# One more head from gathered rows to a dense sum in an audio tower with a product-key layer

### What does this kernel compute?

```python
q = (x @ Wq).reshape(b, n, HEADS, DIM) * DIM ** (-0.5)          # 8 heads of 64
kv_scores, indices = _pk(x, Wq_pk, pk_keys)  # top 16 of the sums of two sides' top 16; softmax of them
ind = indices + offsets[None, None, :, None]                    # 64 * 64 rows for each head
k = jnp.einsum('bnhk,bnhkd->bnhd', kv_scores, keys_table[ind])
v = jnp.einsum('bnhk,bnhkd->bnhd', kv_scores, values_table[ind])
sim = jnp.where(causal, jnp.einsum('bihd,bjhd->bhij', q, k), neg)
out = jnp.einsum('bhij,bjhd->bihd', jax.nn.softmax(sim, axis=-1), v)
```

### What does the change do?

Three heads are summed densely and five gathered (`HG = 5`). Per element that makes 240 gathers for 288, 15 gathered sums for 18, and 96 chunks for 64. The ring of gathered rows holds five halves for four. The table of the dense heads comes in loads of one chunk (64 KB), four in the ring, instead of two chunks (128 KB), four in the ring. The split of the scores into three bfloat16 parts holds the low part of the first side once, where it had a copy for each of the four quarters of the other side; the transposes take it from there by two spans. Several tiles share space: `xT_mid` with `xpad`, `spread_i` and `shifted` with `scratch`, `outb` with `xn_moe`, `gates2` with `logits`.

```diff
-HG = 6
+HG = 5
-RING = 4
+RING = 5
-GROUP, TABS = 2, 4
+GROUP, TABS = 1, 4
-PER = {"act_filled": 256, "act_drained": 274, ...
+PER = {"act_filled": 293, "act_drained": 308, ...
...
-        xpad = sb("xpad", [C, T_IN + 4])
+        xpad_mid = sb("xpad_mid", [128, T_IN + 4])
+        xpad = xpad_mid[0:C, :]
...
-        xT_mid = sb("xT_mid", [C, T])
+        xT_mid = xpad_mid[C:2 * C, 0:T]
...
-        top_key = sb("top_key", [TP, 2 * HG, TOPK])
+        top_key = sb("top_key", [TP, 2 * HG, TOPK], F16)
...
+        spread_i = scratch[:, 0:HG * OCT * TOPK].rearrange("p (h r k) -> p h r k", h=HG, r=OCT)
...
-        X = sb("X", [128, HD // 2, 2, T])
+        X = sb("X", [128, HD, T])
...
-        shifted = sb("shifted", [TP, QUAD, NKEYS])
-        split = sb("split", [TP, NT, HD, 5, 128], BF16)
+        shifted = scratch[:, 0:2 * QUAD * NKEYS].bitcast(F32).rearrange("p (g i) -> p g i", g=QUAD)
+        split = sb("split", [TP, NT, HD, 6 * NKEYS], BF16)
...
-        gates2 = sb("gates2", [TP, NT, NEXP])
+        gates2 = logits
...
-        outb = sb("outb", [TP, NT, C])
+        outb = xn_moe
...
                 for hd in range(HD):
                     for part in range(5):
-                        n = 128 if part == 0 else PARTS
                         b = bank("act")
-                        for i in range(NT):
-                            ins = pe.matmul(b[0:n, columns(i)], split[:, i, hd, part, 0:n], identb[0:TP, 0:TP],
-                                            start=True, stop=True)
+                        first = 3 * NKEYS + 48 * (part - 1)
+                        spans = [(0, 0, 128)] if part == 0 else [(0, 2 * NKEYS, NKEYS), (NKEYS, first, 48)]
+                        for p, lo, n in spans:
+                            for i in range(NT):
+                                ins = pe.matmul(b[p:p + n, columns(i)], split[:, i, hd, lo:lo + n], identb[0:TP, 0:TP],
+                                                start=True, stop=True)
                         at["open"].append(full("act", ins))
...
-                high0 = split[:, tile, heads, 0, 0:NKEYS]
-                mid0 = split[:, tile, heads, 0, NKEYS:]
-                low0 = split[:, tile, heads, 1:, 0:NKEYS]
-                high1, mid1, low1 = (split[:, tile, heads, 1:, lo:lo + 16] for lo in (NKEYS, NKEYS + 16, NKEYS + 32))
+                high0, mid0, low0 = (split[:, tile, heads, lo:lo + NKEYS] for lo in (0, NKEYS, 2 * NKEYS))
+                by_quarter = split[:, tile, heads, 3 * NKEYS:].rearrange("p h (q r i) -> p h q r i", q=4, r=3)
+                high1, mid1, low1 = (by_quarter[:, :, :, r, :] for r in range(3))
...
-                step(dve.tensor_tensor(low0, side[:, 0].unsqueeze(2).broadcast_to([TP, n, 4, NKEYS]),
-                                       mid0.unsqueeze(2).broadcast_to([TP, n, 4, NKEYS]), ALU.subtract))
+                step(dve.tensor_tensor(low0, side[:, 0], mid0, ALU.subtract))
...
             def experts():
+                stored = t.n.get("out_ready", 0)
+                dve.wait_ge(out_stored, (t.value("out_ready", stored) + 1) * 16)
                 layer_norm(h_back, xn_moe)
```

More of the change, by code:

```diff
@@ L52 @@
 F_SLOTS, TAYLOR_SLOTS, EXPERT_SLOTS, CONV_SLOTS, A_SLOTS, SCORE_SLOTS, SPARE_SLOTS = 28, 10, 12, 8, 30, 2, 40
-PER = {"act_filled": 256, "act_drained": 274, "dve_filled": 36, "max_ready": 48, "xn_ready": 4, "var_ready": 7, "std_ready": 7,
+PER = {"act_filled": 293, "act_drained": 308, "dve_filled": 36, "max_ready": 48, "xn_ready": 4, "var_ready": 7, "std_ready": 7,
        "o_ready": 6, "taps_done": 1, "conv_ready": 2, "exp_in": 1, "exp_out": 1, "kexp_in": 3, "kexp_out": 3,
@@ L210, in build @@
         spread_w = sb("spread_w", [128, 2, OCT, TOPK])
-        spread_i = sb("spread_i", [TP, HG, OCT, TOPK], F16)
         gmark = sb("gmark", [TP, NT, HD, 2 * NKEYS], BF16)
@@ L222, in build @@
         Keys_t = fold[:, GROUPS * C:GROUPS * (C + NKEYS)].rearrange("p (n c) -> p n c", c=NKEYS)
-        X = sb("X", [128, HD // 2, 2, T])
+        X = sb("X", [128, HD, T])
         KV = sb("KV", [TP, 2, NT, HG * E])
         pair_of = sb("pair_of", [128, 128], BF16)
-        call16 = sb("call16", [PARTS, 16])
         part_of = sb("part_of", [PARTS, 8, 2, NKEYS], BF16)
@@ L267, in build @@
         Y = moe
-        outb = sb("outb", [TP, NT, C])
+        outb = xn_moe
+        call16 = outb[0:PARTS, 0, 0:16]
         act_bank = [ctx.enter_context(nc.psum_tensor(f"act_bank{i}", [128, 512], F32)) for i in range(ACT_BANKS)]
@@ L740, in ffn_attention @@
                 drained(base["act_drained"])
-                for g in range(HG // 2):
+                for lo in range(0, HG * E, 128):
                     b = bank("act")
+                    n = min(128, HG * E - lo)
                     for i in range(NT):
-                        ins = pe.transpose(b[:, columns(i)], KV[:, 0, i, g * 128:(g + 1) * 128], ident[0:TP, 0:TP])
+                        ins = pe.transpose(b[0:n, columns(i)], KV[:, 0, i, lo:lo + n], ident[0:TP, 0:TP])
                     full("act", ins)
@@ L747, in ffn_attention @@
                     b = bank("act")
-                    p = 64 * (1 - hd % 2)
+                    p = 64 * (1 - (HG + hd) % 2)
                     for i in range(NT):
-                        ins = pe.transpose(b[0:TP, i * E:(i + 1) * E], X[p:p + E, hd // 2, hd % 2, columns(i)],
+                        ins = pe.transpose(b[0:TP, i * E:(i + 1) * E], X[p:p + E, hd, columns(i)],
                                            ident[p:p + E, p:p + E])
@@ L1043, in ffn_attention @@
                 for hd in range(HD):
-                    p = 64 * (hd % 2)
-                    act.activation(KT[p:p + E, (HG + hd) // 2, :], X[p:p + E, hd // 2, hd % 2, :],
+                    p = 64 * ((HG + hd) % 2)
+                    act.activation(KT[p:p + E, (HG + hd) // 2, :], X[p:p + E, hd, :],
                                    ACT.Copy).then_inc(sems["keys_moved"], 1)
                 t.raised("keys_moved", HD + 1)
-                for g in range(HG // 2):
-                    copy_out(KT[:, g, :], take()[:, 0:T])
+                for lo in range(0, HG * E, 128):
+                    n = min(128, HG * E - lo)
+                    copy_out(KT[0:n, lo // 128, :], take()[0:n, 0:T])
                 for hd in range(HD):
@@ L1195, in head_out @@
                     dve.wait_ge(sems["keys_moved"], t.value("keys_moved", t.n["keys_moved"]))
-                dve.tensor_tensor(X[:, hd // 2, hd % 2, :], acc_bank[:, 0:T], scale_all[:, :],
+                dve.tensor_tensor(X[:, hd, :], acc_bank[:, 0:T], scale_all[:, :],
                                   ALU.mult).then_inc(sems["acc_drained"], 1)
@@ L1713, in experts @@
                 after()
-                stored = t.n.get("out_ready", 0)
-                dve.wait_ge(out_stored, (t.value("out_ready", stored) + 1) * 16)
                 step(dve.tensor_tensor(outb[:, :, :], h_back[:, :, :], moe[:, :, :], ALU.add))
```

### What did one profiled run look like?

One profiled execution on the slowest core, in us unless ns is written; L12 is line 12 of the kernel. 1 busy time (PEld: TensorE's weight loads), 2 busy tenths in 40 slices (PEclk: granted clock), 3 DMA queues, 4 the chain that ended last, 5 costly groups with the idle time before them and its releaser, 6 DMA issues.

```text
span 7270.6 us, 117350 instructions
## 1 busy us (share of the span) xinstructions
PE 4714.8 (65%) x29424; PEld 3242.7 (45%) x29424; DVE 3919.3 (54%) x17836; ACT 2257.2 (31%) x5754; POOL 4531.9 (62%) x4647
## 2 busy tenths in 40 slices
PE   3546766667676766666667666766766667675656
PEld 2324544445444444444445344444544445353435
DVE  4754664545556564664545555564664555555222
ACT  2213333232333323333232332323333233331322
POOL 1277666666765666666666765666666666766771
PEclk7667777787777877778787787878778787787776
DMA  0022222122221212222122221212222122222220
GB/s 20 18 62 61 55 56 55 52 55 54 59 56 50 58 50 59 55 54 56 51 56 54 58 57 50 57 52 59 55 54 56 50 56 55 59 57 60 64 64 12
DMA packets 235468, 385.04 MB, mean 53 GB/s; under 512 B 92561, under 2 KB 159698, under 8 KB 234773
## 3 DMA queue, kind: packets, MB, share of 16 engines
q0 software_dynamic: 147456, 302.28, 16.4%
q1 hardware_dynamic: 83022, 72.79, 3.4%
q10 hardware_dynamic: 4296, 1.74, 0.1%
HBM read 374.95 MB, written 1.54 MB: 52 GB/s over the span
## 4 chain that ended last, share of the span: by engine, by line
PE 39%; DVE 28%; POOL 13%; issue 13%; ACT 4%; DMA 1%; DVEq 1%; ACTq 0%; POOLq 0%
POOL rows L448 13%; PE acc_bank L571 4%; PE act_bank L608 4%; PE dve_bank L830 3%; PE act_bank L649 3%; DVE Wt L1187 3%; DVE top_at L1254 3%; PE act_bank L696 3%; PE act_bank L818 2%; PE dve_bank L668 2%; PE act_bank L659 2%; DVE top L1249 2%; DVE negmax L1483 2%; PE dve_bank L687 2%; PE act_bank L541 2%
## 5 line engine op out<-in xcount | busy, mean ns | idle before, releaser
L448 POOL DMA_INDIRECT rows<-in_kv_table,index x4608 | 4517.0, 980 | 2583.7 <-issue 1353.5
L571 PE MATMUL acc_bank<-Wt,table 128*128 128x375 f32 x2048 | 1044.6, 599 | 327.8 <-DVE Wt L1187 258.8
L1187 DVE SCALAR_TENSOR_TENSOR Wt<-d_bank,expS 128x375 f32<-128x375 f32 x1024 | 557.6, 546 | 1259.3 <-PE d_bank L551 735.6
L608 PE MATMUL act_bank<-rows,octet_w 128*32 128x128 f32 x9216 | 430.7, 338 | 713.7 <-DMA rows<-in_kv_table,index 599.7
L989 ACT ACTIVATE probs<-act_bank,negmax 125x125 f32<-125x125 f32 (+2 forms) x768 | 360.5, 469 | 1421.6 <-DVE negmax L1483 1372.5
L1483 DVE TENSOR_REDUCE negmax<-act_bank 125x1 f32<-125x125 f32 (+2 forms) x768 | 316.0, 412 | 837.4 <-PE act_bank L651 804.3
L902 ACT ACTIVATE expS<-act_bank 128x375 f32<-128x375 f32 x1024 | 490.8, 483 | 834.1 <-PE act_bank L542 828.4
L608 PEld LDWEIGHTS act_bank<-rows,octet_w 128*32 128x32 f32 x9216 | 310.8, 134 | 846.9 <-issue 842.0
L649 PE MATMUL act_bank<-keys_hidden,QT 128*125 128x125 f32 (+2 forms) x1536 | 568.6, 457 | 169.1 <-ACT probs L989 135.5
L571 PEld LDWEIGHTS acc_bank<-Wt,table 128*128 128x128 f32 x2048 | 442.2, 235 | 465.3 <-issue 427.4
L659 PE MATMUL act_bank<-ident,probs 125*125 125x125 f32 x1536 | 388.3, 339 | 246.6 <-ACT probsT L902 213.3
(11 more groups left out here) (285 smaller groups left out, 7995.1 us busy)
## 6 DMA issues: line engine op xcount, KB each, us to landing
rows<-in_kv_table,index POOLq DMA_INDIRECT x4608
table<-in_dense_table SPq DMA_DIRECT2D x516, 128.0 KB
xpad<-in_x SPq DMA_DIRECT2D x16, 187.5 KB, 3.5
out<-outb SPq DMA_DIRECT2D x16, 93.8 KB
W<-in_w ACTq DMA_DIRECT2D x2, 512.0 KB
Wq<-in_wq ACTq DMA_DIRECT2D x1, 128.0 KB
Wk<-in_wk ACTq DMA_DIRECT2D x1, 128.0 KB
Wv<-in_wv ACTq DMA_DIRECT2D x1, 128.0 KB
```

The costliest lines, as they stand in the source:

```text
L448: pool.indirect_dma_start(rows[:, n % RING, k, :], None, kv_table, bass.IndirectOffsetOnAxis(index[:, tile, at:at + 1], 0)).then_inc(lande ...
L571: pe.matmul(acc_bank[:, 0:T], table[:, at["tab"], c % GROUP, :], Wt[:, c % W_RING, :], start=(l == 0), stop=(l == CHUNKS - 1)).then_inc(se ...
L608: ins = pe.matmul(b[p:p + 32, 0:2 * E], octet_w[:, n % 2, o // 4, 32 * (o % 4):32 * (o % 4 + 1)], rows[:, got % RING, k, :], start=(o % 4 ...
L1187: dve.scalar_tensor_tensor(Wt[:, c % W_RING, :], d_bank[c % D_BANKS][:, 0:T], TOPK + 0.5, expS[:, c % E_RING, :], ALU.is_gt, ALU.mult).the ...
```

### How fast was the old version?

| | |
|---|---|
| time, median of 3 | 7272.14 us (7269.9 to 7273.03) |
| profiled execution | 7273.57 us, span 7270.6 us |
| PE busy | 4714.8 us (65%) |
| PEld busy | 3242.7 us (45%) |
| DVE busy | 3919.3 us (54%) |
| ACT busy | 2257.2 us (31%) |
| POOL busy | 4531.9 us (62%) |
| chain that ended last | PE 39%, DVE 28%, POOL 13%, issue 13%, ACT 4% |
| mean granted clock of TensorE | 0.768 |

### Did it help?

Change in run time: -1.2%.

| | before | after |
|---|---|---|
| time, median | 7272.11 us | 7180.52 us (7175.39 to 7189.21) |
| ratio to before | | 0.9876, interval 0.9859 to 0.9893 |
| span of the profiled execution | 7270.6 us | 7173.6 us |

What follows compares the result with a forecast made beforehand. It took GpSimd's gathers and TensorE to share the work, with chains through VectorE and ScalarE behind other steady idle time. Sum: 7272 - 450 (rows wait) - 72 (octet matmuls) + 450 (chunks), about 7200 us, range 6980 to 7420.

Steps and rivals of the forecast that it cites:

- Most of the rows wait: TensorE's wait for gathered rows: a sixth fewer gathers and a fifth ring slot remove 450 of 600 us.
- the removed side: Time taken away: 450 us of TensorE's rows wait and 72 us of octet matmuls over the run.
- The two ends: Start and end of the run, where fewer stages overlap, wait on the gather more than the steady part.
- the price of a chunk: TensorE, 32 added chunks per element: two float32 and three bfloat16 matmuls, 2.15 us each, 1100 us over 16 elements.
- the share that shows: Of the added chunks' 1100 us on TensorE, some 60% is absorbed in waits and 450 us show.
- TensorE's clock: Chunks in slots that had none may lift the granted clock; it was 0.78, and 0.90 where TensorE was kept busy.
- The rival: Steady part stays bound by chains in issue order; chunks lengthen each slot, 700 us show, about 7450 us; slower had 0.40.

### Why the prediction came out right in time and wrong in its terms

**The main cause.** The kernel is faster because its ring of gathered rows holds five halves instead of four. With that alone, at six gathered and two dense heads as before, it takes 7007.7 us instead of 7272.9 us: 265 us gained. The ring holds what GpSimd has gathered ahead of TensorE, in halves of 8 gathers each. The exchange of a gathered head for a dense one, which the change is named after, costs time: at five halves in flight it adds 173 us (7007.7 to 7180.5 us), at six halves 213 us (6910.0 to 7123.1 us, where two pairs of weights share a tile to make room, with the same work). Packed as after, with the old heads and the old ring, the kernel takes 7272.9 us, the time of before. Step by step, from 7272.9 us: fifth half -265, gathered head dropped -51 (the third dense head opened, but its chunks left out and its output zero, 6956.9 us), chunks of the third dense head +224, which makes -92. The split holds in this order. The exchange at four halves was not timed. With five gathered heads the kernel took 7523.8 us at three halves, 7180.5 at five and 7123.1 at six; if each further half gives less than the one before, as with six gathered heads (265, then 98 us), the kernel with five gathered heads and four halves would take 7238 to 7352 us. By this estimate the exchange alone lies between 35 us gained and 79 us lost, and at least 57 of the 92 us gained are the fifth half's.

**The forecast of 7200 us and faster was right in time and direction;** 7180.5 us was measured. Its range of 6980 to 7420 us held both signs, and its chances were 0.52 for faster and 0.40 for slower, so the direction was close to open. The steps behind it:

**Most of the rows wait, TensorE's wait for gathered rows, was to go, 450 of 600 us, and the run to be as much shorter: the wait went, the gain was mis-sized.** The wait fell by 526 us, from 599.7 to 73.9. With 72 us for the matmuls that sum the rows of the dropped head, the prediction credited 522 us to the removed side. Measured one after the other, the fifth half gave 265 us and the dropped head 51 us, together 316. A wait that ends is not all gained: with the fifth half alone the rows wait fell by 277 us and the time by 265, near one for one, but dropping the head after that ended 187 of the remaining 323 us of waits and gave 51 us. In the steady part, the 12 full iterations behind the first, there was little rows wait left to end (42.7 us in all 12), and an iteration even grew from 417.8 to 421.6 us. With the head dropped the kernel still opens and searches three heads as dense ones, so the 51 us is net of that work.

**The two ends, where stages are missing, were to wait on the gather more: right.** Before, TensorE waited 124, 73 and 100 us for rows in the three incomplete iterations with gathered sums, and 22 us in a steady one. In two of the three the exchange pays. In the iteration without front stage and key search GpSimd issued almost without a stop, and a fifth half changed it from 349.4 to 344.2 us only, while one head less brought it to 294.1 us. In the iteration without a back stage the fifth half gave 11 us (384.2 to 373.3) and one head less 52 us (to 321.1). In the iteration without a front stage the fifth half gave more, 17 us (386.6 to 369.9), than one head less, 10 us (to 359.5). That is rate against depth: a producer that never waits is too slow, and one that waits again and again while its consumer waits too has too shallow a ring. The steady part before was of the second kind. In one of its iterations, in the same 437 us, GpSimd stood still 69.8 us for a free slot and TensorE 19.7 us for rows. First the waits of GpSimd there, then those of TensorE:

```profile
POOL rows L448 <- issue: 84.4, 277, 0.3
POOL rows L448 <- PE act_bank L608: 69.8, 12, 26.2
```

```profile
PE act_bank L608 <- DMA rows<-in_kv_table,index: 19.7, 3, 9.1
```

The longest of GpSimd's stands is 26 us long. It begins at 2022.7 us, just after TensorE has opened the dense heads of the new iteration, and TensorE sums no rows before 2047.4 us; the timeline of GpSimd shows the first gather behind it:

```profile
2048.86 0.94 POOL L448 DMA_INDIRECT rows<-in_kv_table,index  x1 [26.15 <-PE act_bank L608]
```

What was not gathered in such stands is missing later, when the sums come close together; this link is read from the order in the trace, while what the fifth half gave is measured. A half is 8 gathers 1.25 us apart, so a fifth half bridges 10 us more of a stand. The steady iteration has several (26, 15, 13 and 7 us are the longest) and fell by 18 us. The iteration without a back stage has one long stand of 133 us, which begins ahead of it and ends with its first sum; it fell by only 11 us, though TensorE waits 123.6 us for rows in it. Two large totals alone do not promise that a deeper ring helps. In the iteration without front stage and key search, before, GpSimd waited only 7.1 of 349 us for a slot. These rows stood in the trace of the kernel before. Of the waits, the prediction looked at TensorE's alone and did not ask which of the two kinds its rows wait was; it put the ring and the dropped head into one term.

**A chunk was to cost 2.15 us of TensorE, 1100 us in all, of which 450 would show: the price of a chunk is the step that failed; the share that shows came out near.** The chunks of the third head cost 224 us, measured by leaving them out. TensorE's busy time rose by 485 us for them, less than half of the 1100 us. Its idle time fell by 268 us (2249 to 1981), so 55% of the added busy time was absorbed, where the prediction took 60%. The 2.15 us added up the busy times of the chunk's four matmul lines, which overlap in time and hold stretches at the lower clock; from start to start a chunk takes 1.20 us at a granted clock of 1.00, though the durations of its matmuls add up to 1.84 us there. The Trainium skill ("Perfetto Trace Analysis", Identifying the Most-Contended Engine) says that the busy share of matmuls is not a good measure of the distance to the roofline, because the instructions are pipelined; this overlap is such a pipelining.

**The added chunks were to lift TensorE's clock by keeping it busier: right in direction.** Without the third head's chunks the steady part has TensorE busy 3517 of 5059 us at a granted clock of 0.78; with them 3886 of 5253 us at 0.84. The float32 matmuls of the chunks fall from 603 to 569 ns on average. The Trainium skill ("TensorE: Matmul & The Clock Gate", Part 1) says that the engine is throttled by default and that activity releases it; the two windows agree in direction. How much of the 224 us this spared was not measured apart.

**The rival, that chains in order of issue bound the steady part and each chunk lengthens the work on TensorE, ScalarE and VectorE alike, so that 700 us show: an iteration does get longer, by less, and which engine lengthens it was not shown.** A steady iteration grew from 421.6 to 437.8 us by 32 chunks, 0.51 us each, with no rows wait in either case. Over the 12 iterations TensorE is busy 368 us more and idle 174 us less, VectorE is busy 192 us more and ScalarE 172 us. TensorE's waits for ScalarE changed place: at the first matmul of an attention unit they rose from 117.1 to 301.4 us, and at the transpose of the probabilities 245 us of them (187.1 and 58.0) went away. Whether TensorE's own work, VectorE's mask or ScalarE's exponential lengthens the iteration was not tried.

The two mis-sized terms, 206 us too much gained (522 for 316) and 226 us too much lost (450 for 224), cancelled. That the time came out within 20 us is luck.

### What carries over to other kernels?

Before a rate is relieved by moving work to another engine, look at both ends of the buffer between producer and consumer. If both wait on each other at different times and more than once, as here GpSimd 69.8 us and TensorE 19.7 us in one iteration, the buffer may be too shallow, and one more slot can be worth more than the move: 265 us gained against 173 us lost. One long stand of the producer is another case: where GpSimd stood 133 us at once, a slot more gave 11 us. When one change holds a deeper buffer and moved work, time them apart, since the sum of the two (92 us gained) says nothing of either. The Trainium skill ("Perfetto Trace Analysis", Optimization Strategy) counts the same gap repeating on an engine as a hint at too few buffers; the rows wait of 267.9 us in 12 like iterations, down to 42.7 us with one more half, agrees.

### What had not been expected of the hardware

Where GpSimd does not wait, the median spacing from one indirect DMA to the next is 1.25 us, 0.94 us of it busy, in every variant, with three, four, five and six halves ahead. And the start-to-start time of a group of five matmuls was 1.20 us at a granted clock of 1.00, where the busy times by line of the kernel before, at a mean clock of 0.768, come to 2.15 us for such a group: even for a part that runs without a gap, the sum was too high by a factor of 1.8, because it counts overlap twice and holds stretches at the lower clock.
